# Node table and second group's slots taken into the next pass, weights loaded in the first stage

**Profile.** How to read it: one execution, slowest core, us unless ns; L and a number is a source line. 1 busy time by engine, 2 the same in 40 slices (tenths; PEclk the granted TensorE clock), 3 DMA queues, 4 the chain that set the end, 5 groups by cost and what they waited for, 6 DMA issues and landing times. The chain is left out here.

```text
span 5041.8 us, 86606 instructions
## 1 busy us (share of the span) xinstructions
PE 3797.8 (75%) x18560; PEld 2933.6 (58%) x18561; DVE 3554.7 (71%) x11328; ACT 1846.1 (37%) x5457; POOL 3516.7 (70%) x3615
## 2 busy tenths in 40 slices
PE   4498989898989898989897466666666666566665
PEld 4366666666666676766665355555555555455554
DVE  8788888888888888888885565555555565565555
ACT  0133333333333333333332144444444444344443
POOL 0477777777777777777774277777777777777775
PEclk9799999999999999999998688888888888888888
DMA  1466666666666666665667244444444444644443
GB/s 69 111 167 174 168 173 163 168 163 168 163 168 163 168 163 168 162 170 163 168 162 114 70 111 112 112 112 112 112 112 112 112 111 111 107 112 111 112 112 86
DMA packets 546641, 679.47 MB, mean 135 GB/s; under 512 B 341873, under 2 KB 379359, under 8 KB 546221
## 3 DMA queue, kind: packets, MB, share of 16 engines
q0 software_dynamic: 172416, 464.26, 35.5%
q1 hardware_dynamic: 359216, 201.09, 15.2%
q10 hardware_dynamic: 14976, 13.69, 0.8%
HBM read 648.41 MB, written 29.43 MB: 134 GB/s over the span
## 5 line engine op out<-in xcount | busy, mean ns | idle before, releaser
L644 POOL DMA_INDIRECT rows<-in_x,picked x1785 | 1768.9, 991 | 658.2 <-issue 590.2
L1577 POOL DMA_INDIRECT nbr<-nodetab,nbr_idx x1700 | 1625.1, 956 | 530.6 <-issue 505.2
L692 PE MATMUL bank<-rows,hot 128*128 128x320 f32 x3570 | 1226.4, 442 | 25.6 <-DMA rows<-in_edge 17.7
L677 PE MATMUL bank<-w_edge,feats 128*128 128x258 f32 x3264 | 1000.3, 397 | 226.0 <-ACT bank L821 210.7
L1607 PE MATMUL bank<-nbr,w 128*128 128x258 f32 x3400 | 1043.9, 471 | 99.8 <-ACT w L1650 97.3
L821 ACT COPY bank<-b_edge 128x258 f32<-128x258 f32 x1635 | 610.3, 378 | 1351.6 <-DVE unused L1081 1346.6
L1607 PEld LDWEIGHTS bank<-nbr,w 128*128 128x128 f32 x3400 | 802.0, 243 | 293.4 <-ACT w L1650 138.5
L1639 ACT ACTIVATE w<-off,logit 128x128 f32<-128x128 bf16 x1700 | 523.7, 388 | 1216.5 <-DVE logit L1710 1216.5
L1081 DVE SCALAR_TENSOR_TENSOR unused<-bank,a_relu 128x258 bf16<-128x258 f32 x1632 | 684.2, 422 | 255.2 <-PE bank L677 229.0
L677 PEld LDWEIGHTS bank<-w_edge,feats 128*128 128x128 f32 x3264 | 570.0, 195 | 401.6 <-ACT bank L821 279.4
L1598 PE MATMUL bank<-ident,w 128*128 128x128 f32 x1700 | 293.0, 322 | 674.2 <-ACT w L1639 674.1
(11 more groups left out here) (321 smaller groups left out, 3962.8 us busy)
## 6 DMA issues: line engine op xcount, KB each, us to landing
feats<-in_edge SPq DMA_DIRECT2D x408, 256.0 KB, 2.9
rows<-in_edge SPq DMA_DIRECT2D x255, 128.0 KB, 3.1
rows<-in_x,picked POOLq DMA_INDIRECT x1785
nbr<-nodetab,nbr_idx POOLq DMA_INDIRECT x1700, 2.8
rows<-in_edge SPq DMA_DIRECT2D x153, 160.0 KB, 3.3
nodetab<-tab ACTq DMA_DIRECT2D x52, 129.0 KB, 3.3
x_blk<-in_x SPq DMA_DIRECT2D x52, 128.0 KB, 2.1
x_rows<-u_n ACTq DMA_DIRECT2D x52, 128.0 KB
```

Source lines behind the costliest of these rows:

```text
L644: pool.indirect_dma_start(out=rows[:, STARTS[j] + s, 0:D], out_offset=None, in_=a["x"], in_offset=bass.IndirectOffsetOnAxis(ap=picked[j][: ...
L677: mm(y, feats[:, f0 * P:(f0 + 1) * P], w_edge[:], start=False, stop=True, skip_group_check=True).then_inc(o["y_ready"], 1)
L692: ins = mm(S_PS, hot[j % HR][:, s - STARTS[j], :], rows[:, s, :], start=(s == 0), stop=(s == SA - 1), skip_group_check=True)
L1577: pool.indirect_dma_start(out=nbr[:, TOFF[u] + k, :], out_offset=None, in_=nodetab, in_offset=bass.IndirectOffsetOnAxis(ap=nbr_idx[u][:, k ...
```

**Timings so far.**

| | before |
|---|---|
| median of three runs | 5039.31 us (5039.14 to 5044.42) |
| profiled execution: its time, its span | 5043.63 us, 5041.8 us |
| TensorE matmul busy | 3797.8 us (75%) |
| VectorE busy | 3554.7 us (71%) |
| ScalarE busy | 1846.1 us (37%) |
| GpSimd busy | 3516.7 us (70%) |
| second stage opens, first gather | 159.2 us, 185.8 us |
| one gather on GpSimd, x1785 | 991 ns mean |

**Computes.**

```python
msg_in = concatenate([nodes[senders], edges64])          # 206250 x 320
agg = segment_sum(msg_in @ W_message, receivers)
h = layer_norm(relu(agg) + nodes, aggr_scale, aggr_bias)
new = layer_norm(nodes + relu_mlp_skip(h, 3 layers), out_scale, out_bias)
x1 = layernorm(nodes + new)
h = leaky_relu(x1 @ w_W + w_b)                           # the node table
edge_h = leaky_relu(edges128 @ ew_W + ew_b)
e = concatenate([h[tgt], h[nbr], edge_h]) @ a_W + a_b
alpha = softmax of e over the edges of one tgt
out = layernorm(x1 + leaky_relu(segment_sum(alpha * h[nbr], tgt)))
```

**Modification.** The weights get buffers that live from the first stage on; SP loads them there behind the index loads, and VectorE derives its columns from them at the end of the block counts. In the second stage ScalarE copies the first source numbers before anything else, and VectorE clears its buffers after the first one-hot tiles. Of the node table, the sum with `w_b` stays at tile 30 and goes to a buffer of its own; the leaky ReLU and the two dot products come at tiles 10 and 11 of the next pass, and `take_p`, which stores the table, at tile 14 of the next pass instead of tile 31. The block table has one more entry in front for that. The output norm adds x and measures at tile 24 instead of 23. The slots of the second group of 16 tiles are built at tiles 6 and 9 of the next pass instead of 26 and 28, and its sort begins at tile 13 instead of 12, its packing, turning and storing one tile later too. The last pass's drain gets the table of the last block.

```diff
+        w_edge = sb("w_edge", [P, D + 2], F32, early)
+        b_edge = sb("b_edge", [P, D + 2], F32, early)
+        row = {n: sb(f"row_{n}", [P, D], F32, early)[:] for n in
+               ("a_tgt", "a_nbr", "w_b", "aggr_scale", "aggr_bias", "out_scale", "out_bias")}
+        ab_col = sb("ab_col", [P, 1], F32, early)
+        w_msg = sb("w_msg", [P, KC + 1, D], F32, early)
+        w_mlp = sb("w_mlp", [P, 3, KC, D], F32, early)
+        b_mlp = sb("b_mlp", [P, 3, KC], F32, early)
+        w_node = sb("w_node", [P, KC, D], F32, early)
+        a_relu = sb("a_relu", [P, D + 2], F32, early)
+        b_low = sb("b_low", [P, 2, KC], F32, early)
...
+                def load(dst, src):
+                    sp.dma_start(dst, src).then_inc(weights_in, 16)
+
+                load(w_edge[:, 0:D], a["ew_W"])
...
+                dve.wait_ge(weights_in, W_LOADS * 16)
+
+                link(v.tensor_scalar(b_low[:], b_mlp[:, 0:2, :], -1.0, None, ALU.mult))
+                link(v.tensor_tensor_reduce(junk[:], w_edge[:, 0:D], a_edge[:], 1.0, 0.0, ALU.mult, ALU.add,
+                                            w_edge[:, D:D + 1]))
...
             def block_at(eng, p):
+                return eng.value_load(block_i[:, bass.ds(p + 1, 1)], min_val=0, max_val=NB)
+
+            def table_at(eng, p):
                 return eng.value_load(block_i[:, bass.ds(p, 1)], min_val=0, max_val=NB)
...
                 def sort(w, u, tiles, last=False):
 
                     if tiles[0] == 0:
+                        pe.wait_ge(o["slot_ready"], w * 4 + (u * 2 + 2))
                         if u == 0:
-                            pe.wait_ge(o["slot_ready"], w * 4 + 4)
                             pe.wait_ge(o["tagged_ready"], w + 1)
...
-                        for u, first in enumerate((4, 12)):
+                        for u, first in enumerate((4, 13)):
                             if first <= kk < first + 4:
                                 sort(p, u, tuple(range((kk - first) * 4, (kk - first) * 4 + 4)))
                         if kk == 9:
                             triangle(p)
-                        if kk in (9, 17):
-                            turn_rows(p, (9, 17).index(kk))
+                        if kk in (9, 18):
+                            turn_rows(p, (9, 18).index(kk))
...
                 def take_p(d):
-                    at = block_at(act, d)
+                    at = table_at(act, d)
                     act.wait_ge(nx["tab"], d + 1)
...
-                node = {4: take_s, 7: deviation(0), 11: take_h0, 12: lift_h0, 15: lift_h1, 23: deviation(1), 25: deviation(2),
-                        29: take_x1, 31: take_p}
+                node = {4: take_s, 7: deviation(0), 11: take_h0, 12: lift_h0, 14: take_p, 15: lift_h1, 23: deviation(1),
+                        25: deviation(2), 29: take_x1}
...
-                s.activation(std[:], eps[0][:], ACT.Sqrt, bias=eps[0][:, 0:1]).then_inc(nx["root"], 1)
+                tile = tile_at(act, 0)
+                for j in range(NB_SUMS):
+                    pick(0, j, tile)
+                for u in range(U):
+                    s.copy(at_now[u][:], dump[:]).then_inc(o["at_ready"], 1)
+                s.activation(std[:], ones[:, 0:1], ACT.Sqrt, bias=ones[:, 0:1]).then_inc(nx["root"], 1)
                 act.wait_ge(nx["root"], 1)
...
+                take_p(n + 1)
+                wait_alone(act, (nx["p"], n + 2), (nx["x1_out"], n * 16 + 16))
...
                     step(d, v.scalar_tensor_tensor(u2[:], u2[:], rstd[:, 0:1], row["out_bias"], ALU.mult, ALU.add))
+
+                def add_x_again(d):
                     step(d, v.tensor_tensor(u2[:], u2[:], x_blk[:], ALU.add))
                     measure(d)
 
                 def last_norm(d):
                     scaled(d, 2)
-                    dve.wait_ge(nx["p"], d)
                     v.tensor_scalar(x1_cur[:], u2[:], mv[:, 0:1], rstd[:, 0:1], ALU.subtract, ALU.mult).then_inc(nx["x1"], 1)
 
-                def table(d):
+                def take_hidden(d):
                     dve.wait_ge(nx["hid"], d + 1)
-
-                    dve.wait_ge(nx["tab_out"], d * 16)
-                    step(d, v.tensor_tensor(u2[:], ND[:, 0:D], row["w_b"], ALU.add))
-                    step(d, v.scalar_tensor_tensor(tab[:, 0:D], u2[:], SLOPE, u2[:], ALU.mult, ALU.max))
-                    step(d, v.tensor_tensor_reduce(u2[:], tab[:, 0:D], row["a_nbr"], 1.0, 0.0, ALU.mult, ALU.add,
+                    step(d, v.tensor_tensor(hidden_cur[:], ND[:, 0:D], row["w_b"], ALU.add))
+
+                def table(d, more=0):
+
+                    dve.wait_ge(nx["tab_out"], d * 16 + more * 16)
+                    step(d, v.scalar_tensor_tensor(tab[:, 0:D], hidden_cur[:], SLOPE, hidden_cur[:], ALU.mult, ALU.max))
+
+                def scores(d, more=0):
+                    step(d, v.tensor_tensor_reduce(hidden_cur[:], tab[:, 0:D], row["a_nbr"], 1.0, 0.0, ALU.mult, ALU.add,
                                                    tab[:, D:D + 1]))
-                    step(d, v.tensor_tensor_reduce(u2[:], tab[:, 0:D], row["a_tgt"], 1.0, 0.0, ALU.mult, ALU.add,
+                    dve.wait_ge(nx["p"], d + more)
+                    step(d, v.tensor_tensor_reduce(hidden_cur[:], tab[:, 0:D], row["a_tgt"], 1.0, 0.0, ALU.mult, ALU.add,
                                                    p_cur[:]))
                     v.memset(stats[:], 0.0).then_inc(nx["tab"], 1)
-                    assert count[0] == NDV, count[0]
-
-                node = {5: add_x, 7: first_norm, 12: residual(0), 15: residual(1), 18: residual(2), 21: out_sum, 23: out_norm, 25: last_norm,
-                        30: table}
+
+                node = {5: add_x, 7: first_norm, 10: table, 11: scores, 12: residual(0), 15: residual(1), 18: residual(2), 21: out_sum,
+                        23: out_norm, 24: add_x_again, 25: last_norm, 30: take_hidden}
...
-                        if kk in (18, 21, 26, 28):
-                            slots(p, (18, 21, 26, 28).index(kk))
-                        if kk in (17, 20, 25):
-                            tag_keys(p, (17, 20, 25).index(kk))
+                        if kk in (6, 9):
+                            slots(p, 2 + (6, 9).index(kk))
+                        if kk in (18, 28):
+                            slots(p, (18, 28).index(kk))
+                        if kk in (17, 20, 26):
+                            tag_keys(p, (17, 20, 26).index(kk))
...
+                        if kk == 25:
+                            one_hot(p + 1, 0)
...
-                        if kk == 24:
-                            one_hot(p + 1, 0)
...
-                dve.sem_inc(o["slot_ready"], 4)
-                dve.sem_inc(nx["s"], 1)
                 tile = tile_at(dve, 0)
                 base_of(0)
                 local(0, tile)
                 one_hot(0, 0)
                 one_hot(0, 1)
+                link(v.memset(tab[:], 1.0))
+                for n, e in enumerate((LN_EPS, LN_EPS, RES_EPS)):
+                    link(v.memset(eps[n][:], e))
+                link(v.tensor_tensor(not_after[:], iota[:, 0:L].unsqueeze(1).to_broadcast([P, L, L]),
+                                     iota[:, 0:L].unsqueeze(2).to_broadcast([P, L, L]), ALU.is_le))
+                link(v.memset(slot[:], 0.0))
+                link(v.memset(tagged[:], 0.0))
+                link(v.memset(hb[:], 0.0))
+                link(v.memset(r_cur[:], 0.0))
+                link(v.memset(r_rest[:], 0.0))
+                link(v.memset(s_cur[:], 0.0))
+                link(v.memset(hidden_cur[:], 0.0))
+                link(v.memset(rank_two[:], 0.0))
+                dve.sem_inc(o["slot_ready"], 2)
+                dve.sem_inc(nx["s"], 1)
```

More of the change, by code:

```diff
@@ L172, in build @@
         src_i = sb("src_i", [P, NTA], I32, early)
-        pass_tab = sb("pass_tab", [P, C * P + 1], I32, early)
+        pass_tab = sb("pass_tab", [P, C * P + 2], I32, early)
         block_i, tile_i, edges_i = pass_tab[0:1, :], pass_tab[32:33, 0:C * P], pass_tab[64:65, 0:C * P]
         base_go = sb("base_go", [P, C * P, 2], BF16, early)
+        w_edge = sb("w_edge", [P, D + 2], F32, early)
[9 more added lines that the diff above has]
+        b_low = sb("b_low", [P, 2, KC], F32, early)
         with ExitStack() as ctx:
@@ L230, in build @@
             blank = sb("blank", [P, RC * P], F32, ctx)
+            a_edge = sb("a_edge", [P, D], F32, ctx)
+            ew_b = sb("ew_b", [P, D], F32, ctx)
+            junk = sb("junk", [P, D], F32, ctx)
+            weights_in = stage_sem("weights_in")
             idx_in = stage_sem("idx_in")
@@ L248, in build @@
             PACK = 512 // NB
+            W_LOADS = 1 + 3 + 6 + 1 + KC * 5 + 1 + 3
             block = ctx.enter_context(nc.Block())
@@ L256, in _ @@
                 sp.dma_start(src_i[:], a["src"][:, 0:NTA]).then_inc(idx_in, 16)
+                def load(dst, src):
+                    sp.dma_start(dst, src).then_inc(weights_in, 16)
+                load(w_edge[:, 0:D], a["ew_W"])
```

(60 more changed lines are left out.)

**Forecast.** The prediction took second-stage passes to be bound by TensorE's wait for ScalarE's bias copy, with the gain capped by GpSimd's transfers. Sum: 5039 - 122 (passes) - 18 (start) = about 4900 us, 8 in 10 between 4855 and 4970.

**Effect.** The kernel now needs 1.4% less time.

| | before | after |
|---|---|---|
| median | 5039.97 us (6 runs, 5035.76 to 5044.42) | 4967.39 us (6 runs, 4964.94 to 4970.95) |
| ratio | | 0.9856, 95% interval 0.9844 to 0.9869 |
| span of the profiled execution | 5041.8 us | 4972.5 us |
| first gather of the second stage | 185.8 us | 158.5 us |
| sum of the first pass taken (DVE `s_cur`) | 243.9 us | 219.1 us |

The change makes the kernel 1.4% faster: 72.6 us by the medians. In the two profiled executions the spans differ by 69.3 us: about 24.8 at the start and 48 x 1.13 = 54.3 in the passes, less 6.2 in the last two passes and 3.6 behind them.

A forecast was written before the change was run, and what follows sets the result against it.

The forecast's parts named there:

- What bounded the pass before: End of each second-stage pass: TensorE waits for ScalarE's bias copy, 4.3 us a pass; ScalarE waits 2.7 for node-table scores.
- its 4.3: TensorE's wait in the pass's last quarter for ScalarE's bias copy, put at 4.3 us a pass.
- The cap by GpSimd: Second stage: GpSimd's 37 indirect transfers a pass, with only 2.39 us standing, cap the gain.
- The size of the cap: GpSimd needs about 48.0 of 50.4 us, so about 2.4 us a pass come back, 51 x 2.4 = 122 us.
- The moved work disappears in the second quarter: About 3.5 us of moved work mostly disappears in a pass's second quarter, where VectorE is busy 7.59 of 12.60 us.
- The start: Second stage's opening: loading weights in the first stage saves about 18 us, net of 3 us of preparation moved there.
- The forecast's slower case: VectorE falls behind at tiles 6 to 14, TensorE stands 1 us longer a pass: about 5070 us; slower given 0.03.
- Its milder case: VectorE falls behind in a pass's first half, TensorE's waits only move forward: gain 1 us a pass; no separate chance.

**Why the prediction was right in its course and 67 us short.**

The forecast was 4900 us with a range of 4855 to 4970; the kernel took 4967.39, faster as forecast and only 2.6 us inside the range. That it lies inside is partly luck: of the 140 us forecast, 72.6 came.

**What bounded the pass before: right, and it is the main cause.** The forecast named ScalarE's 2.7 us wait for the node table's scores at the end of each pass, which held the bias copies and with them TensorE. With the table's steps alone taken into the next pass the kernel took 4985.07 us beside 5040.91 (ratio 0.9893, 54 us less): the pass fell from 50.33 to 49.26 us, where the whole change's falls to 49.20. The other part is the start: with it alone the kernel took 5017.39 us beside 5040.91 (ratio 0.9957, 22 less). The two add up to 76 us; the whole change measured 72.6. One reading in the forecast is loose: 42.8 us of waits over 10.5 passes are 4.1 us a pass; its 4.3 is the hole in one pass's last quarter, 12.60 - 8.31.

**The cap by GpSimd: right as a mechanism.** After the change GpSimd has no gap over 0.31 us between its 37 indirect transfers a pass. With 3 gathers of each pass left out the changed kernel took 4905.25 us (0.9755 of the kernel before, where the change alone is at 0.9856), about 51 less, and its pass fell from 49.20 to 48.20 us; the kernel before lost only 7 us by the same, and its pass nothing.

**The size of the cap: the term that was mis-sized.** The forecast took 48.0 us for GpSimd's pass, from 50.4 less one wait of 2.39, and so 2.4 us a pass and 122 us in all. The passes gained 1.13 us, 54 in all. The 48.0 holds only if the 37 transfers go on taking 0.996 us on average, as they did in the passes before: 37 x (0.996 + 0.305) = 48.1. They took 1.026 us: 37 x (1.026 + 0.305) = 49.2. A transfer that nothing delays takes about 0.945 us in either kernel. What is beyond that is, for the larger part, from transfers that begin while VectorE is inside an instruction with two SBUF inputs and end about 0.82 us behind that instruction; five kinds of such instructions hold 91% of it after the change. In all it is 37 x (0.996 - 0.945) = 1.9 us a pass before and 3.0 after. While GpSimd had slack such delays were part of a wait that existed anyway; now that it paces the passes each is added to the time. The passes are alike (most 49.1 to 49.2 us), so that the same transfers are struck again and again: the 90 of 1127 transfers that began inside a key tag of 0.99 us make up 37% of the excess. This is read transfer by transfer from the traces. No run took the collisions away, and an attempt to add some (3 comparisons a pass, 4965.04 us or 0.9875 of the kernel before; 3 memsets in their place, 4989.45 us or 0.9919) missed, since transfers began only in the first 0.01 us of a comparison and were not delayed there.

With the table's steps alone moved the mean transfer was 0.985 us, which would let GpSimd run a pass in 47.7 us, about the forecast's 48.0; there the other engines set the pass. So the rise to 49.2 came with the rest of the change (slots, sort, output norm, start) and the phase that it gave the two engines. Which part does it stays open: of these only the start was run by itself, on the kernel before.

The Trainium skill has a rule for this, in "SBUF — State Buffer", section "SBUF: two separate sides": VectorE in a 2-port mode, or with two SBUF inputs against a GpSimd operation that reads SBUF, and GpSimd share one port pair; whoever starts first has it for the whole instruction, and the other is blocked. The trace agrees where VectorE is first (these gathers read their source numbers, `picked`, from SBUF): the transfer ends 0.82 us behind VectorE's instruction in five kinds of instruction, and no delay shows beside 288 instructions that took one of their inputs from PSUM. Where the two start together it agrees only in part: a comparison that a transfer began with took 0.86 us for 0.82, far less than the transfer's own 0.95, so the transfer did not keep VectorE out for its whole length.

**"The moved work disappears in the second quarter": half right.** In the changed kernel the chain ran the second and third pass at 47.7 and 48.0 us, before GpSimd's 49.2 set in, and with 3 gathers fewer it ran at 48.2. That is 2.1 to 2.6 of the 4.3 us that TensorE had stood. Much of the rest turned into waits that were small while TensorE was late: 1.9 us a pass for the tagged keys at the head of the first sort (0.6 before), and twice 0.5 for bias copies. Even without GpSimd's limit the 4.3 us were not to be had.

**The start: 18 us forecast, 22 to 25 measured.** The sum of the first pass is taken 24.8 us earlier. The forecast took off 3 us for the preparation moved into the first stage, but that stage did not get longer (the second opened at 156.5 us for 159.2). What clearing the buffers beside the first gathers saved was not measured by itself.

**Left out of the sum: the end.** The last two passes took 6.2 us longer and the drain with the rest of the kernel 3.6. With the table's steps alone moved the last two passes took 127.8 us, against 134.6 before and 140.8 after the whole change, so it is not the table that makes them longer. Why they are is open.

**The rivals.** The forecast's slower case (VectorE falls behind at tiles 6 to 14 and costs more than is freed, 5070 us) did not come: the chain got faster. Its milder case, a gain of only 1 us a pass because TensorE's waits move forward, has nearly the measured size of 1.13 but not the cause: TensorE does wait earlier in the pass now, yet taking 3 of GpSimd's gathers away brought another 1.0 us a pass with VectorE's work unchanged.

**What to carry to other kernels.**

When a wait is removed, the next limit is the engine whose stream had the least slack, and its speed there must be taken without the delays that its slack used to hide, and then with them added in full. In these traces GpSimd's indirect transfers are lengthened by VectorE instructions with two SBUF inputs that have been under way for 0.04 us or more when they begin, so in a kernel paced by such transfers the phase between the two engines is worth reading, transfer by transfer, before a gain is put down. An experiment that adds work to shift such a phase measures the new phase, not the price of a collision.

**What the runs showed that was not expected.**

- Memsets with no input cost more than comparisons with two: 4989.45 us against 4965.04, the same number and nearly the same length (0.76 and 0.83 us), by where the other collisions fell.
- A transfer that began with a VectorE comparison, within 0.01 us, was not delayed; the comparison took 0.86 us for 0.82. From 0.04 us on all 1539 transfers in eight kernels were delayed.
- The same edit, three gathers fewer, is worth 7 us in one kernel, none of it in the steady passes, and about 50 in its successor.
- A gap of 0.30 us stands between one of GpSimd's transfers and the next even where nothing holds them up: 37 of them are 11 us, more than a fifth of each pass.
